# A hybrid layer on eight cores: the load of the vectors apart from the weights, the exponentials ahead of the decay chain, two products in high and low parts, and a quarter of a weight fold moved ahead

### What is the reference?

```python
def attn(x, Wp1, bp1, Wp2, bp2, conv_w, conv_b, Wa, ba, Wx, bx, Lam, Wp3, bp3):
    x1 = gelu(x @ Wp1.T + bp1)                       # projection one
    x2 = relu((x @ Wp2.T + bp2) @ conv_w.T + conv_b) # projection two and the convolution
    r = sigmoid(x2 @ Wa.T + ba)
    i = sigmoid(x2 @ Wx.T + bx)
    a = exp(-8 * softplus(-Lam) * r)
    g = sqrt(1 - a * a) * (i * x2)
    h[t] = a[t] * h[t-1] + g[t]                      # over the 512 tokens
    return (x1 * h) @ Wp3.T + bp3

def lru(u, x_re, x_im, nu_log, theta_log, gamma_log, B_re, B_im, C_re, C_im, D):
    lam = exp(-exp(nu_log)) * (cos(exp(theta_log)) + 1j * sin(exp(theta_log)))
    xn = lam * (x_re + 1j * x_im) + exp(gamma_log) * (u @ (B_re + 1j * B_im).T)
    return 2 * real(xn @ (C_re + 1j * C_im).T) + u @ D.T

def ffn(h):                                          # three blocks
    for blk in range(3):
        y = qlora(h, 2 * blk)                        # 4-bit weight with scales, plus a rank-32 product
        y = gelu(layernorm(y, gamma[blk], beta[blk]))
        h = qlora(y, 2 * blk + 1) + h
    return h

x = x + attn(layernorm(x))
x = x + ffn(layernorm(x))
x = x + lru(layernorm(x))
x = x + ffn(layernorm(x))
```

### Which lines change?

The vectors get a load and a tile of their own, ahead of the load of the fold's weights, and the users of vectors wait for that load. On VectorE two steps of the exponentials come before the first norms and the rest right behind them; the decay chain follows in pieces, before and behind the second pair's statistics and norms. Projection one (both pairs) and the convolution of pair 1 are done on fp32r parts: ScalarE writes the high part of weight and activation, VectorE the low part, and the new `linear_features_parts` issues three products instead of one. A third quarter of the recurrent unit's fold, `fold_lru(1, 0)`, moves ahead of projection three; the state's products move behind the transposes of layer norm two, and the row's further, behind the last quarter. Scaling and completing feed-forward weight 5, and ScalarE's high part of it, come earlier. The counts in the waits on `n_hi` shrink by two, since pair 1 of layer norm one no longer counts there.

```diff
@@ -90,7 +90,8 @@
 
     x_d = dram("x", [P, NT, D])
     rows_d = dram("bias_rows", [NROW - 1, D])
-    fold_vec_d = dram("w_fold_vectors", [P, 2 * KC * D + VW])
+    vec_d = dram("vectors", [P, VW])
+    wfold_d = dram("w_fold", [P, 2, KC, D])
     wp1_d = dram("w_p1", [P, KC, D])
     wgate_d = dram("w_gates", [P, 2, KC, D])
     wp3_d = dram("w_p3", [P, KC, D])
@@ -130,12 +131,13 @@
         HS = [sb(f"HS{j}", [P, KC, PT]) for j in range(NPAIR)]
 
         W = sb("W", [P, NW, 2, KC, D], F32R)
-        FOLDVEC = sb("FOLDVEC", [P, 2 * KC * D + VW])
-        WFOLD = FOLDVEC[:, 0:2 * KC * D].rearrange("p (a k d) -> p a k d", a=2, k=KC)
-        vec = FOLDVEC[:, 2 * KC * D:]
+        WFOLD = sb("WFOLD", [P, 2, KC, D])
+        vec = sb("vec", [P, VW])
         WP1 = sb("WP1", [P, KC, D])
         WC = sb("WC", [P, KC, D])
         WGATE = sb("WGATE", [P, 2, KC, D])
+        WP1S = sb("WP1S", [P, 2, KC, D], F32R)
+        WCS = sb("WCS", [P, 2, KC, D], F32R)
         WP3 = sb("WP3", [P, KC, D])
         LORA = sb("LORA", [P, 2, 2, D])
         LO = {i: sb(f"LO{i}", [P, KC, D]) for i in COPIED}
@@ -195,7 +197,7 @@
 
 
         ld_x = sems("x_loaded", NPAIR)
-        ld = {k: sem(k + "_loaded") for k in ("rows", "fold", "p1", "gate", "p3", "lora", "b", "c", "d")}
+        ld = {k: sem(k + "_loaded") for k in ("vec", "rows", "fold", "p1", "gate", "p3", "lora", "b", "c", "d")}
         ld_q, ld_sc = sems("q_loaded", NLIN), sems("scales_loaded", NLIN)
         warm_set = sem("warm_up_zeros")
         rcm_zero, rcm_ready = sem("row_factors_zeroed"), sem("row_factors")
@@ -205,6 +207,8 @@
         lrow_high = sem("lru_row_high")
         fold_mm, bconv_mm, bconv_done = sem("conv_folded"), sem("conv_bias_folded"), sem("conv_bias")
         conv_copied = sem("conv_weight_copied")
+        conv_hi, conv_lo, p1_hi, p1_lo = sem("conv_weight_high"), sem("conv_weight_low"), sem("p1_weight_high"), sem("p1_weight_low")
+        n1_hi, n1_lo = sems("ln1_high", NPAIR), sems("ln1_low", NPAIR)
         lora_mm, lo_copied = sem("lora_folded"), sem("lora_copied")
         wf_done, wf_hi, wf_lo = sem("weight_whole"), sem("weight_high"), sem("weight_low")
         lam_abs, lam_exp, ea_ready = sem("lam_abs"), sem("lam_exp"), sem("decay_scale")
@@ -310,7 +314,8 @@
                 sy.dma_start(X[:, TPP * j:TPP * (j + 1)], x_d[:, TPP * j:TPP * (j + 1)]).then_inc(ld_x[j], 16)
 
             pair(0)
-            sy.dma_start(FOLDVEC[:], fold_vec_d).then_inc(ld["fold"], 16)
+            sy.dma_start(vec[:], vec_d).then_inc(ld["vec"], 16)
+            sy.dma_start(WFOLD[:], wfold_d).then_inc(ld["fold"], 16)
             pair(1)
             sy.dma_start(WGATE[:], wgate_d).then_inc(ld["gate"], 16)
             sy.dma_start(WP1[:], wp1_d).then_inc(ld["p1"], 16)
@@ -388,7 +393,7 @@
                     if into_h and t >= TPP:
                         pe.wait_ge(n_lo, KC * (NPAIR * (r == LN4) + 1))
                     elif r == LN3 and t >= TPP:
-                        pe.wait_ge(n_hi, NT * LN3 + t - TPP + 1)
+                        pe.wait_ge(n_hi, NT * LN3 - TPP + t - TPP + 1)
                     elif r == LN2:
                         pe.wait_ge(lo_copied, COPIED.index(4) + 1)
                     elif r == LN3:
@@ -412,26 +417,43 @@
 
             def fold_conv_bias():
 
-                pe.wait_ge(ld["fold"], 16)
+                pe.wait_ge(ld["vec"], 16)
                 for m in range(KC):
                     for k in range(KC):
                         ins = pe.matmul(XB[:, 0, m:m + 1], WFOLD[:, 1, k, m * P:(m + 1) * P], col(V_BP2, k),
                                         start=(k == 0), stop=(k == KC - 1))
                 ins.then_inc(bconv_mm, 1)
 
+            def linear_features_parts(out_of, w, hi, lo, tail=None):
+
+                for m in range(KC):
+                    for k in range(KC):
+                        for wp in range(2):
+                            pe.matmul(out_of(m), w[:, wp, k, m * P:(m + 1) * P], hi[:, k, :], start=(k == 0 and wp == 0), stop=False)
+                        ins = pe.matmul(out_of(m), w[:, 0, k, m * P:(m + 1) * P], lo[:, k, :], start=False, stop=(k == KC - 1))
+                    if tail:
+                        ins.then_inc(tail, 1)
+                return ins
+
             def project2(j):
 
                 if j == 0:
                     pe.wait_ge(conv_copied, 1)
-                pe.wait_ge(n_hi, TPP * (j + 1))
-                linear_features(lambda m: (B, A)[j][m][:, 0:PT], WC, H[j], cv_mm)
+                    pe.wait_ge(n_hi, TPP)
+                    linear_features(lambda m: B[m][:, 0:PT], WC, H[j], cv_mm)
+                    return
+                pe.wait_ge(conv_lo, 1)
+                pe.wait_ge(n1_lo[1], TPP)
+                linear_features_parts(lambda m: A[m][:, 0:PT], WCS, HH[1], HL[1], cv_mm)
 
             def project1(j):
                 if j == 0:
                     pe.wait_ge(ld["p1"], 16)
                     for c in range(KC):
                         pe.wait_ge(x2_done[c], NPAIR)
-                linear_features(lambda m: A[m][:, j * PT:(j + 1) * PT], WP1, H[j]).then_inc(p1_mm, 1)
+                    pe.wait_ge(p1_lo, 1)
+                    pe.wait_ge(n1_lo[0], 1)
+                linear_features_parts(lambda m: A[m][:, j * PT:(j + 1) * PT], WP1S, HH[j], HL[j]).then_inc(p1_mm, 1)
 
             def gate_a(j):
                 if j == 0:
@@ -478,7 +500,7 @@
 
                 slot = W_FF0 + 2 * b
                 out = [ffa_bank(use, j, i) for i in range(TPP)]
-                ln = NT * (LN2, LN4)[use]
+                ln = NT * (LN2, LN4)[use] - TPP
                 if use == 0 and j == 0:
                     pe.wait_ge(wf_hi, parts_of_weight(2 * b))
                     pe.wait_ge(wf_lo, parts_of_weight(2 * b))
@@ -525,7 +547,7 @@
                                     pe.wait_ge(wf_done, 2)
                                     pe.wait_ge(lo_copied, len(COPIED))
                                 else:
-                                    pe.wait_ge(n_hi, NT * LN4)
+                                    pe.wait_ge(n_hi, NT * LN4 - TPP)
                             else:
                                 pe.wait_ge(g_done, KC * (NPAIR * f + j - 1) + c + 1)
                         ins = pe.transpose(T[:, c, (t % TPP) * P:(t % TPP + 1) * P], NRM[:, t, c * P:(c + 1) * P], ident[:])
@@ -618,7 +640,7 @@
                 else:
                     pe.wait_ge(x_done, NT + t + 1)
                 if t < NT - 1:
-                    pe.wait_ge(n_hi, NT * LN3 + t + 1)
+                    pe.wait_ge(n_hi, NT * LN3 - TPP + t + 1)
                 else:
                     pe.wait_ge(n_hi_fourth, 1)
                 for k in range(KC):
@@ -646,13 +668,12 @@
             lora(range(NLO))
             fold_lru(0, 0)
             fold_lru(0, 1)
+            fold_lru(1, 0)
             project3(0)
             lora(range(NLO, NLIN))
             project3(1)
+            turn_norm(LN2, 0)
             state_columns()
-            turn_norm(LN2, 0)
-            fold_lru(1, 0)
-            state_row()
 
             def last_layer(use):
                 for i in range(TPP):
@@ -671,6 +692,7 @@
                 ffa(use, 0, 0)
                 if use == 0:
                     fold_lru(1, 1)
+                    state_row()
                 turn_norm((LN2, LN4)[use], 1)
                 for b in range(NBLK):
                     ffa(use, b, 1, lambda: fft(use, b, 0))
@@ -694,7 +716,7 @@
         @block.scalar
         def _(act):
 
-            act.wait_ge(ld["fold"], 16)
+            act.wait_ge(ld["vec"], 16)
             act.activation(sp[:, 0], vec[:, V_LAM * KC:(V_LAM + 1) * KC], ACT.Abs).then_inc(lam_abs, 1)
             act.wait_ge(lam_abs, 1)
             act.activation(sp[:, 1], sp[:, 0], ACT.Exp, scale=-1.0).then_inc(lam_exp, 1)
@@ -813,8 +835,16 @@
             norm_copy(LN1, 0)
             act.wait_ge(fold_mm, KC)
             act.activation(WC[:], flat3(B[0]), ACT.Identity).then_inc(conv_copied, 1)
+            act.wait_ge(conv_copied, 1)
+            act.activation(WCS[:, 0], WC[:], ACT.Identity).then_inc(conv_hi, 1)
+            act.wait_ge(ld["p1"], 16)
+            act.activation(WP1S[:, 0], WP1[:], ACT.Identity).then_inc(p1_hi, 1)
             conv_out(0)
-            norm_copy(LN1, 1)
+            for t in tiles(1):
+                act.wait_ge(ln_turn, t + 1)
+                act.activation(HH[1][:, :, t % TPP * P:(t % TPP + 1) * P], norm_bank(LN1, t), ACT.Identity).then_inc(n1_hi[1], 1)
+            act.wait_ge(n_hi, TPP)
+            act.activation(HH[0][:], H[0][:], ACT.Identity).then_inc(n1_hi[0], 1)
             gate_tanh_a(0)
             conv_out(1)
             act.wait_ge(logs_done, 1)
@@ -836,12 +866,11 @@
                 lora_copy(i)
             weight_high(0)
             weight_high(1)
+            for c in range(KC):
+                h_start_high(LN2, 0, c)
+            ln_squares(LN2, 1)
             act.wait_ge(state_mm, 1)
```

(57 more changed lines are left out.)

### What did one profiled run look like?

How to read it: one execution, slowest core, us unless ns; L and a number is a source line. 1 busy time by engine, 2 the same in 40 slices (tenths; PEclk the granted TensorE clock), 3 DMA queues, 4 the chain that set the end, 5 groups by cost and what they waited for, 6 DMA issues and landing times.

```text
span 109.3 us, 2031 instructions; the slowest of 8 cores (107.1 to 109.3 us)
## 1 busy us (share of the span) xinstructions
PE 100.9 (92%) x656; PEld 87.0 (80%) x656; DVE 79.6 (73%) x281; ACT 68.3 (62%) x179; POOL 45.4 (42%) x113
## 2 busy tenths in 40 slices
PE   6979989999999789999998998999988999999890
PEld 6967978887786467788977987987676999999790
DVE  1059966998998299998979865667757778778261
ACT  4004236599926429996988888554578688787700
POOL 6530328878887802514404314233551440441200
PEclk9999999999999999999999999999999999999999
DMA  1999999999300000000000000000000000000112
GB/s 36 158 340 342 304 270 370 326 331 339 137 0 0 0 0 6 3 0 3 0 0 0 6 0 0 0 0 0 6 0 0 0 0 0 0 12 0 48 48 96
DMA packets 3855, 8.69 MB, mean 79 GB/s; under 512 B 442, under 2 KB 964, under 8 KB 3588
## 3 DMA queue, kind: packets, MB, share of 16 engines
q1 hardware_dynamic: 3844, 8.56, 25.1%
HBM read 8.03 MB, written 0.52 MB: 78 GB/s over the span
## 4 chain that ended last, share of the span: by engine, by line
PE 40%; POOL 25%; ACT 11%; issue 9%; DVE 8%; DMA 5%; POOLq 1%
PE BB L546 6%; PE T L531 6%; DMA X<-x 5%; PE BB L550 5%; POOL rstd L915 4%; PE A L360 4%; POOL rstd L921 4%; PE XA L360 3%; ACT NRM L711 3%; ACT SQ L787 3%; POOL small L970 3%; PE XB L360 3%; POOL small L972 2%; POOL small L969 2%; DVE NRM L1053 2%
## 5 line engine op out<-in xcount | busy, mean ns | idle before, releaser
L921 POOL TENSOR_TENSOR rstd<-ss,mhalf 128x1 f32<-128x1 f32 x24 | 15.2, 647 | 28.6 <-ACT SQ L787 28.6
L915 POOL TENSOR_TENSOR rstd<-ve,mhalf 128x1 f32<-128x1 f32 x16 | 9.4, 594 | 19.1 <-ACT NRM L711 13.5
L810 ACT ACTIVATE G<-T,FOLDVEC,gam 128x256 f32<-128x256 f32 x24 | 12.2, 562 | 3.9 <-PE T L531 3.8
L531 PE MATMUL T<-ident,NRM 128*128 128x128 f32 x48 | 9.3, 293 | 1.4 <-ACT NRM L795 1.1
L1022 DVE CAST GH<-G 128x256 fp32r<-128x256 f32 x24 | 6.9, 293 | 5.0 <-ACT G L810 4.8
L546 PE MATMUL BB<-GH,W 128*128 128x256 f32 x64 | 10.3, 283 | 0.1
L711 ACT ACTIVATE NRM<-X,sbias 128x256 f32<-128x256 f32 x12 | 6.1, 506 | 5.6 <-DVE sbias L1035 5.5
L1025 DVE TENSOR_TENSOR GL<-G,GH 128x256 fp32r<-128x256 f32 x24 | 9.0, 418 | 0.0
L1053 DVE TENSOR_SCALAR NRM<-X,nmean,rstd 128x256 f32<-128x256 f32 x12 | 4.8, 410 | 5.7 <-POOL rstd L915 5.7
L546 PEld LDWEIGHTS BB<-GH,W 128*128 128x128 f32 x64 | 8.8, 190 | 0.2 <-ACT W L704 0.2
L531 PEld LDWEIGHTS T<-ident,NRM 128*128 128x128 f32 x48 | 5.1, 141 | 4.6 <-ACT NRM L795 4.1
(11 more groups left out here) (251 smaller groups left out, 281.3 us busy)
## 6 DMA issues: line engine op xcount, KB each, us to landing
QI<-q SPq DMA_DIRECT2D x6, 256.0 KB, 13.3
WF<-scales SPq DMA_DIRECT2D x6, 256.0 KB, 13.1
BN<-lru_b SPq DMA_DIRECT2D x1, 1024.0 KB, 11.7
CT<-lru_c SPq DMA_DIRECT2D x1, 1024.0 KB, 13.6
FOLDVEC<-w_fold_vectors SPq DMA_DIRECT2D x1, 536.0 KB, 7.1
X<-x SPq DMA_DIRECT2D x2, 256.0 KB, 6.3
WGATE<-w_gates SPq DMA_DIRECT2D x1, 512.0 KB, 8.1
WP<-w_p SPq DMA_DIRECT2D x2, 256.0 KB, 8.5
```

The costliest lines, as they stand in the source:

```text
L531: ins = pe.transpose(T[:, c, (t % TPP) * P:(t % TPP + 1) * P], NRM[:, t, c * P:(c + 1) * P], ident[:])
L810: act.activation(G[j][:, c], T[:, c, 0:PT], ACT.Gelu, scale=gam[:, b, c:c + 1], bias=col(V_BET + b, c)).then_inc(g_done, 1)
L915: pool.tensor_tensor(rstd[:, t:t + 1], ve[:, t:t + 1], mhalf[:], ALU.pow).then_inc(ln_rstd, 1)
L921: pool.tensor_tensor(rstd[:, t:t + 1], ss[:, t:t + 1], mhalf[:], ALU.pow).then_inc(ff_rstd, 1)
```

### How long did it take before?

| | before |
|---|---|
| median of 3 runs | 111.1 us (111.05 to 117.12) |
| profiled execution's own time | 111.07 us |
| its span, slowest core (core 5) | 109.3 us |
| spans of the cores | 107.1 to 109.3 us |
| PE busy | 100.9 us (92%), granted clock 1.00 |
| DVE busy | 79.6 us (73%) |
| ACT busy | 68.3 us (62%) |
| POOL busy | 45.4 us (42%) |
| DMA | 8.69 MB, most of it in the first 28 us |

### What did the forecast say?

Bound: Pool's chain to 37.24 us, TensorE nearly full ahead of it. Projection three 4 us late, about 3 given back, first feed-forward product with row 1.2 to 1.7 late, less a few tenths: plus 1.1, 112.2 us, range 110.1 to 113.9.

### What happened to the run time?

Change in run time: +2.1%.

| | before | after |
|---|---|---|
| median | 111.07 us (4 runs) | 113.08 us (4 runs, 112.75 to 114.22) |
| ratio | | 1.0212, 95% interval 1.0175 to 1.0248 |
| profiled execution's own time | 111.07 us | 114.22 us |
| spans of the cores | 107.1 to 109.3 us | 108.9 to 112.4 us |
| PE busy, slowest core | 100.9 us | 102.7 us |

The kernel became 2.0 us slower; the forecast was 1.1. Medians and spans count every execution; ratios and intervals leave out those in which one die was over 1% longer than the other at a lower clock, or which took over 1.5% more than the fastest of the same kernel. The view of the cores is the one to look at first: span and mean granted TensorE clock of each.

What follows compares the result with a forecast made beforehand.

Steps and rivals of the forecast that it cites:

- Nearly nothing is gained at Pool: Pool's angles, behind the second pair's two rstds (1.06 us), would begin near 15.3 us against 15.54.
- Gate one begins 3.2 us late: TensorE's first gate, behind the second norms, decay steps, convolution's low part and eviction: about 17.6 us instead of 14.4.
- Products in parts save 0.85 us: Three-part products at 0.354 us against 0.425: 0.28 us saved in the second convolution, 0.57 in projection one.
- Projection three ends 4 us later: Late gate one, less 0.85 us for parts, plus 1.7 for the fold quarter ahead: end near 40.3 us.
- 3 are given back behind Pool's chain: About 3 us returned after projection three: wait for Pool, fold quarter and state row leave that stretch.
- the loss grows from 1.2 us to at most 1.7: First feed-forward product 1.2 us late through VectorE's weight and low parts; with the state row 1.2 to 1.7.
- rearranged weights return a few tenths: Behind the late first feed-forward product, rearranged weights win back a few tenths of a us, leaving plus 1.1 in all.

### Why the prediction had the direction and not the size

The main cause of the measured 2.0 us is TensorE's clock, which the forecast of 1.1 us left out: it accounts for about 1.5 us. VectorE works two chains of tiny steps, the exponentials and the softplus. No longer alternating, they put off the second pair's statistics and norms, and TensorE waits for these and for an eviction behind them: 1.2 to 2.6 us in all ahead of its first gate, where it was 0.3 to 0.5 us before. With the two chains alternating again the wait there was 0.3 us and no core lost its clock at that place. On some cores the granted clock falls to 0.50, the 1.2 GHz level, behind the wait, for some 3 to 6 us. Those cores are 1.7 to 2 us longer than the others (in the four runs 111.1 against 109.4 us in the median, 9 of 32 core executions, at least one each time), and the slowest core is the time. Each of the four times lies 1.8 us above its longest span, and the longest core at full clock spanned 109.4 to 109.9 us; so without the falls the time would be about 111.5 us (an estimate from these figures) instead of 113.1.

Ten products of zeros in the idle stretches test it. Two kernels that differ in nothing else, on the same cores of the same chip, both with state row and weight 5 in their old order, had 6 of 16 core executions fallen without them and 0 of 20 with them, and the longest of these cores went from 110.6 to 108.8 us in the mean. Put into the changed kernel itself, they left none of 16 fallen and a longest core of 109.55 us, against the 111.1 us that the same four cores of the changed kernel had in other runs.

The rest, 0.5 us of the time and 0.9 us of the median core at full clock, is what two opposite effects leave. Counted from the first statistics, so from the landing of the tokens, core 5 needs 2.1 us more: 0.8 up to the first feed-forward product and 1.3 behind it, where the state row comes late. And the tokens land earlier, since the small load of the vectors comes between them and the weights.

Point by point:

- Nearly nothing is gained at Pool, since its angles wait behind the second pair's rstds: right. On core 5 the state ended 30.9 us behind the first statistics, before 31.1.
- Gate one begins 3.2 us late: right in kind, 2.8 us measured on core 5 (11.08 us behind the first statistics against 8.25).
- Products in parts save 0.85 us: too high. Projection one took 3.11 instead of 3.55 us and the second convolution 1.60 instead of 1.72, 0.56 us together. 0.118 us for each part holds in a run of them, not for the first ones behind a plain fp32 product.
- Projection three ends 4 us later, of which 3 are given back behind Pool's chain: right within a few tenths, 3.6 and 2.8 on core 5. The first feed-forward product began 0.8 us later behind the first statistics, where 1.2 us was forecast for its parts, and at 40.54 us on core 5, earlier than the 42.21 of before, as the tokens had landed earlier.
- With the late state row the loss grows from 1.2 us to at most 1.7, and rearranged weights return a few tenths of it: mis-sized. All that follows the first feed-forward product took 68.4 instead of 67.1 us on core 5, 1.3 us more where 0 to 0.5 was forecast, and nothing was returned: the distances behind that product stay 1.1 to 1.5 us over those of before. With row and weight 5 in their old order, two cores at full clock had 67.2 and 67.1 us there, so this order is the whole of the 1.3 us. As the first feed-forward product then begins 0.7 us later, the order as a whole costs 0.65 us of the median span (two kernels that differ in it alone, both with the products of zeros: 109.3 and 108.65 us).
- Left out, in favour of the change: the early load. With only the load split, the kernel took 111.91 against 112.55 us, 0.55% less. The sum had counted each stage from one common start, so it did not have this.
- Left out, against it, and the step that failed: the sum took every TensorE product at its duration of before, though it had itself put over 3 us of delay ahead of gate one. The eight records of that gate took 1.97 us before; in the changed kernel they still took 1.97 us on the five cores that kept their clock, and 3.48 to 3.75 us on the three that did not. This alone lifts the time from about 111.5 to 113.1 us.

That the forecast of 1.1 us lies near the 0.9 us by which the cores at full clock grew (median span 109.4 against 108.5 us of before) is luck: counted from one start, as the sum did it, core 5 lost 2.1 us, and the earlier landing, which the sum did not have, hid more than half of it in the median.

The Trainium skill, "TensorE: Matmul & The Clock Gate", section "Part 1: The HAM clock gate", states that the array's clock is set by how busy TensorE has lately been and is 1.2 GHz when cold and 2.4 GHz when warm. By that rule the idle stretch should have been priced, and the 3.75 us at a granted clock of 0.50 agree with it.

Why the same idle stretch brings the half clock on one core and not on the next is open. Its length seems to have a part in it and does not decide alone. In the three profiles with such a stretch (the changed kernel twice, and once with the old order of row and weight; 24 cores) eight cores fell, with 1.57 to 2.51 us of waiting ahead of gate one. None of the six with 1.39 us or less fell, and none of the three with the longest waits, 2.60 and 2.61 us, did either; seven between 1.54 and 2.15 us kept their clock as well.

The change also turned the limit of the first 40 us from Pool to TensorE and VectorE (Pool's share of the chain of waits went from 25% to 7% on the slowest core). So it pays for a slower TensorE where the kernel before had slack. On a chip where both dies have a stretch at a granted clock of 0.81 to 0.82, the cores of the changed kernel that had not fallen were 1.7 us over the kernel before, in the first runs 0.9 us; that this exposure is the reason is argued from the chain, not shown by a run of its own.

### What carries over to other kernels?

A delay put ahead of TensorE costs its own length, and perhaps the half clock behind it. Wherever a sum leaves TensorE idle for a microsecond or two, add a term for the products that follow, and remember that the slowest of eight cores sets the time: 9 falls in 32 core executions were enough to slow all four runs. Two chains of tiny dependent steps should be checked for what they hide in each other: alone their steps cost 0.205 us each, and as pairs the same, so 17 steps of the one that no longer hide in 17 of the other cost up to 3.5 us of VectorE's time (an estimate, 17 times 0.205). And before a chain is moved ahead, look at what else its consumer waits for: here Pool stood behind the second pair's variances, and the exponentials were ready 2.5 us too soon. Where the cores begin at different times, count each stage from the landing of the tokens and the landing by itself; otherwise a gain in one hides a loss in the other.

### What did the runs show of the hardware?

- The fall to a granted clock of 0.50 behind an idle stretch came on 9 of 32 core executions in each of two sets of runs, the second on a chip where TensorE had a stretch at 0.81 besides, on single cores, with neighbours on the same die at the higher clock. Where ten 128x128 products of zeros were put there, none of 36 such executions (cores 0 to 3 of two kernels) fell.
- When the idle stretch was moved to 36 us (4.4 us with 1.04 us of work on one core), the half clock followed there; 15 of 16 executions of cores 0 to 3 then had a mean clock of 0.985 or less.
- With a load of 536 KB queued right behind the tokens' load, the first statistics began at 3.8 to 6.2 us on the eight cores of one profile; with a 24 KB load in between they began at 3.4 to 4.8 us on all 56 cores of seven profiles.
